# A gated delta-rule layer with feed-forward on one core: the steps written out, the row sums moved, the feed-forward groups paired

**Profile.** One profiled execution on the slowest core, in us unless ns is written; L12 is line 12 of the kernel. 1 busy time (PEld: TensorE's weight loads), 2 busy tenths in 40 slices (PEclk: granted clock), 3 DMA queues, 4 the chain that ended last, 5 costly groups with the idle time before them and its releaser, 6 DMA issues. The chain is left out here.

```text
span 4941.8 us, 254781 instructions
## 1 busy us (share of the span) xinstructions
PE 4206.1 (85%) x111204; PEld 3059.1 (62%) x111204; DVE 3384.7 (68%) x6633; ACT 2204.1 (45%) x5640; POOL 1340.3 (27%) x2070
## 2 busy tenths in 40 slices
PE   5888888888888888888888888888888888886887
PEld 3666666666666666666666666666666666664444
DVE  4777777777777777767777777776777777772322
ACT  3544544445545454444544445444544544542110
POOL 1232232333323223233232323323233232330000
PEclk8999999999999999999999999999999999998988
DMA  1000000000000000000000000000000000001000
GB/s 32 8 9 9 9 9 9 10 6 9 8 9 9 9 9 9 9 6 9 9 8 9 9 9 9 9 9 6 9 8 10 9 9 9 9 5 52 9 9 9
DMA packets 71214, 51.45 MB, mean 10 GB/s; under 512 B 22864, under 2 KB 69072, under 8 KB 69968
## 3 DMA queue, kind: packets, MB, share of 16 engines
q1 hardware_dynamic: 69968, 33.63, 2.5%
HBM read 31.52 MB, written 2.10 MB: 7 GB/s over the span
## 5 line engine op out<-in xcount | busy, mean ns | idle before, releaser
L874 DVE SCALAR_TENSOR_TENSOR conv<-bank,conv_h,conv 128x510 f32<-128x510 f32 (+2 forms) x1152 | 856.6, 744 | 67.5 <-ACT conv L705 22.6
L409 PE MATMUL bank<-hT,w_qkv 128*128 128x512 f32 x1536 | 762.2, 620 | 7.1 <-DVE conv L874 6.2
L941 DVE TENSOR_TENSOR kq<-kq,totals 128x512 f32<-128x512 f32 (+1 forms) x768 | 528.3, 688 | 331.8 <-PE bank L451 331.8
L1077 POOL TENSOR_TENSOR totals<-totals 128x128 f32<-128x128 f32 (+4 forms) x640 | 182.5, 285 | 1899.3 <-PE bank L451 1899.3
L451 PE MATMUL bank<-kq,ksuf 128*32 128x32 f32 x23552 | 560.5, 208 | 112.6 <-issue 107.2
L1081 POOL TENSOR_TENSOR ksuf<-ksuf,totals 128x256 f32<-128x256 f32 (+1 forms) x768 | 530.9, 691 | 111.5 <-PE bank L451 111.2
L451 PEld LDWEIGHTS bank<-kq,ksuf 128*32 128x32 f32 x23552 | 445.4, 117 | 144.1 <-issue 118.4
L730 ACT ACTIVATE Pm_high<-bank 128x256 f32<-128x256 f32 x256 | 97.6, 381 | 957.7 <-PE bank L470 957.7
L962 DVE TENSOR_TENSOR X<-bank,X 128x256 f32<-128x256 f32 x768 | 324.8, 423 | 253.2 <-PE bank L485 223.4
L485 PEld LDWEIGHTS bank<-Pm_low,X 128*32 128x32 f32 x20480 | 241.7, 112 | 404.5 <-issue 332.0
L485 PE MATMUL bank<-Pm_low,X 128*32 128x16 f32 x20480 | 302.8, 186 | 167.7 <-issue 147.5
(11 more groups left out here) (159 smaller groups left out, 8080.9 us busy)
## 6 DMA issues: line engine op xcount, KB each, us to landing
w_qkv<-in_L_attn_wk SPq DMA_DIRECT2D x32, 128.0 KB, 2.3
w_qkv<-in_L_attn_wq SPq DMA_DIRECT2D x32, 128.0 KB, 3.1
w_qkv<-in_L_attn_wv SPq DMA_DIRECT2D x32, 128.0 KB, 3.3
w_o<-in_L_attn_wo SPq DMA_DIRECT2D x32, 128.0 KB, 2.0
w<-in_L_attn_w SPq DMA_DIRECT2D x3, 1024.0 KB, 7.2
y_sb<-in_L_attn_x SPq DMA_DIRECT2D x1, 2048.0 KB, 8.6
f_b<-in_L_attn_f_b SPq DMA_DIRECT2D x32, 64.0 KB, 3.1
g_b<-in_L_attn_g_b SPq DMA_DIRECT2D x32, 64.0 KB, 1.8
```

Source lines behind the costliest of these rows:

```text
L409: mm = pe.matmul(PJ[i % 2][:, :], w_qkv[:, i, k, :], hT[:, k, pair * COLS:(pair + 1) * COLS], start=(k == 0), stop=(k == KD - 1))
L874: op = dve.scalar_tensor_tensor(out=acc[:, :, back:], in0=src[:, :, :S - back], scalar=w, in1=acc[:, :, back:], op0=ALU.mult, op1=ALU.add)
L941: op = dve.tensor_tensor(view, view, tot.unsqueeze(1).unsqueeze(3).to_broadcast([P, 2, r, m]), ALU.mult)
L1077: pool.tensor_tensor(total(q, l + 1), tot[:, :, 0], tot[:, :, 1], ALU.mult).then_inc(total_up, 1)
```

**Starting point.**

- time, median of 3: 4942.7 us (4927.0 to 4955.41)
- profiled execution, own time: 4943.65 us
- its span: 4941.8 us
- PE, busy share of the span: 85%
- PE weight load: 62%
- VectorE: 68%
- ScalarE: 45%
- GpSimd: 27%
- instructions in the span: 254781

**Reference program.**

```python
h = _rmsnorm(x, norm1_w)
q, k, v = (silu(short_conv(h @ w, conv)) for each of q, k, v)      # 4 taps, 32 heads x 128
g = -exp(A_log) * softplus(h @ f_a @ f_b + dt_bias)
beta = sigmoid(h @ b_w)
# per head, over the 256 tokens, with l2-normalised q and k:
St = St * exp(gt)[..., None]
err = einsum('bhk,bhkv->bhv', kt, St)
St = St + bt[..., None, None] * kt[..., None] * (vt - err)[..., None, :]
ot = einsum('bhk,bhkv->bhv', qt, St)
og = o * sigmoid(h @ g_a @ g_b);  og = og * rsqrt(mean(og * og) + EPS)
x1 = x + (og * onorm_w) @ wo
h2 = _rmsnorm(x1, norm2_w)
attn = x1 + silu(h2 @ w1) * (h2 @ w3) @ w2                         # 1024 wide
x = _layernorm(x + attn)
g = (x @ gate_w.T) * gate_s;  u = (x @ up_w.T) * up_s              # 704 wide
x = _layernorm(x + ((silu(g) * u) @ down_w.T) * down_s)
```

**Modification.** It has three parts. The steps are written out one after the other by a plain Python loop in place of the loop on the chip (SyncE, which issues the loads, keeps its own), so that semaphore values and slices are constants. In each slot the row sums come after `inverse_x(4)` and `pairs_level(6)` on TensorE, and what follows them, `norms` on VectorE and `rho` on GpSimd, after the work of level 6. The feed-forward part takes its groups in two pairs without a loop: the two groups of a pair alternate between the stages, tiles have a copy for each of the two, the weight transposes stand between the first down products, and the weight loads have separate semaphores. In the diff a line that is only "..." marks what is left out; removed lines of the feed-forward part can be seen in the kernel above.

```diff
@@ -652,11 +652,11 @@
                 if ahead:
                     decay_projection(g, 2, t)
                     decay_projection(g, 3, t)
-                if front:
-                    sums(t, o)
                 if middle:
                     inverse_x(4, t, q)
                     pairs_level(6, t, q, j)
+                if front:
+                    sums(t, o)
                 if back:
                     outputs(t, j)
                 if middle:
@@ -1038,11 +1038,11 @@
                     decay_x(g, 2)
                     decay_x(g, 3)
                     decay_exp1(g)
-                if front:
-                    norms(t, j)
                 if middle:
                     x_update(4, t, q)
                     level(6, t, q, j)
+                if front:
+                    norms(t, j)
                 if back:
                     dve.wait_ge(o_mm, t)
                     dve.wait_ge(gate_ready, t)
@@ -1102,12 +1102,12 @@
                 if middle:
                     level(4, t, q)
                     level(5, t, q)
+                if middle:
+                    level(6, t, q)
                 if front:
                     pool.wait_ge(sums_ready, t + 2)
                     need(pool, r_ready, t + 1)
                     pool.tensor_tensor(rho[:, :], sk4[:, :], powers[:, 0, 0:CH], ALU.pow).then_inc(rho_ready, 1)
-                if middle:
-                    level(6, t, q)
                 if front:
                     need(pool, u1_mm, t)
                     pool.tensor_tensor(X[:, o, 0, :].rearrange("p (n i) -> p n i", n=CH), eye, wide(gamma[:, o, :]),
@@ -1118,17 +1118,9 @@
 
 def run_slots(eng, slot):
 
-    full = dict(front=True, middle=True, back=True, outp=True)
-    slot(-1, 3, -1, front=True)
-    slot(0, 0, 0, front=True, middle=True)
-    slot(1, 1, 0, front=True, middle=True, back=True)
-    with eng.Fori(0, H - 1) as h:
-        for i in range(PAIRS):
-            slot(PAIRS * h + 2 + i, (2 + i) % PAIRS, h + (2 + i) // PAIRS, ahead=(i == 0), **full)
-    slot(STEPS - 2, 2, H - 1, **full)
-    slot(STEPS - 1, 3, H - 1, middle=True, back=True, outp=True)
-    slot(STEPS, 0, H, back=True, outp=True)
-    slot(STEPS + 1, 1, H, outp=True)
+    for t in range(-1, STEPS + 2):
+        slot(t, t % PAIRS, t // PAIRS, front=t < STEPS - 1, middle=0 <= t < STEPS, back=0 < t <= STEPS, outp=t > 1,
+             ahead=t % PAIRS == 2 and t < STEPS - 2)
 
 
 def feed_forward(nc, ins, out, ctx, bank, y_sb, ident, n2w, powers):
...
@@ -1150,35 +1142,47 @@
     sc = sb("sc", [P, 2, IK])
     half_s = sb("half_s", [P, 2, IK])
     down_s = sb("down_s", [P, KD])
-    xin = sb("xin", [P, CH, D])
+    xin = sb("xin", [P, 2, CH, D])
     sq = sb("f_sq", [P, D])
-    ssq = sb("f_ssq", [P, CH])
-    ms = sb("f_ms", [P, CH])
-    rs = sb("f_rs", [P, CH])
-    h2 = sb("h2", [P, CH, D])
-    hT = sb("f_hT", [P, KD, COLS])
+    ssq = sb("f_ssq", [P, TILES])
+    ms = sb("f_ms", [P, TILES])
+    rs = sb("f_rs", [P, TILES])
+    h2 = sb("h2", [P, 2, CH, D])
+    hT = sb("f_hT", [P, 2, KD, COLS])
     th = sb("f_th", [P, 2, COLS])
     t1 = sb("f_t1", [P, 2, COLS])
-    gT = sb("gT", [P, FK, COLS])
+    gT = sb("gT", [P, 2, FK, COLS])
     res = sb("res", [P, CH, D])
     stats = sb("stats", [P, CH, 6])
     mv = sb("mv", [P, CH, 2])
     var = sb("var", [P, CH])
     rstd = sb("rstd", [P, CH])
-    x2 = sb("x2", [P, CH, D])
-    fin = sb("fin", [P, CH, D])
-
-    w_in, x_in, out_done = sem("f_w_in"), sem("f_x_in"), sem("out_done")
+    x2 = sb("x2", [P, 2, CH, D])
+    fin = sb("fin", [P, 2, CH, D])
+
+    w13_in, w2_in, raw_in, down_in = sem("w13_in"), sem("w2_in"), sem("raw_in"), sem("down_in")
+    x_in = [sem("f_x_in0"), sem("f_x_in1")]
+    out_done = [sem("out_done0"), sem("out_done1")]
     w_turned, w_copied, scales_ready = sem("w_turned"), sem("w_copied"), sem("scales_ready")
     ssq_done, ms_done, rs_done, h2_done = sem("f_ssq_done"), sem("f_ms_done"), sem("f_rs_done"), sem("f_h2_done")
     turned, hT_done = sem("f_turned"), sem("f_hT_done")
     up_mm, tanh_done, gated = sem("up_mm"), sem("f_tanh_done"), sem("gated")
     down_mm, res_done = sem("down_mm"), sem("res_done")
     var_done, rstd_done, ln_done = sem("var_done"), sem("rstd_done"), sem("ln_done")
-    UNITS = FK + IK
+
+    stages = [(phase, 2 * two + i) for two in range(PAIRS // 2) for phase in range(2) for i in range(2)]
+    units = [(FK, IK)[phase] for phase, _ in stages]
+    before = [sum(units[:s]) for s in range(len(stages) + 1)]
+    TURNS = 3 * IK
+
+    def stage(phase, g):
+        return stages.index((phase, g))
 
     def rows(i):
         return P if i < IK - 1 else LASTI
+
+    def width(s, f):
+        return P if stages[s][0] == 0 else rows(f)
 
     xr = ins["L0_attn_x"].rearrange("b (c p) d -> p (b c) d", p=P)
     outr = out.rearrange("b (c p) d -> p (b c) d", p=P)
...
+            def turn_weights(first, last):
+                for n in range(first, last):
+                    i, c = n // IK, n % IK
+                    if n == 0:
+                        pe.wait_ge(raw_in, 16 * 4)
+                        pe.wait_ge(hT_done, 4)
+                    if n == 2 * IK:
+                        pe.wait_ge(scales_ready, 1)
+                    need(pe, w_copied, n - 1)
                     for k in range(KD):
...
+            def turn(s):
+                phase, g = stages[s]
+                if phase == 0:
+                    pe.wait_ge(h2_done, g + 1)
+                else:
+                    pe.wait_ge(ln_done, stage(0, g) + 1)
+                    pe.wait_ge(w_copied, TURNS)
+                src = h2 if phase == 0 else x2
                 for k in range(KD):
...
+            def up(s, first, last):
+                phase, g = stages[s]
+                pe.wait_ge(hT_done, 2 * s + 2)
+                if s == 0:
+                    pe.wait_ge(w13_in, 16 * 2)
+                for f in range(first, last):
+                    m = width(s, f)
+                    need(pe, gated, before[s] + f - 1)
+                    for i in range(2):
+                        w = (w1, w3)[i] if phase == 0 else gate_T[:, i, :, :]
+                        for k in range(KD):
+                            mm = pe.matmul(bank[2 + 2 * i + f % 2][0:m, :], w[:, k, f * P:f * P + m], hT[:, s % 2, k, :],
+                                           start=(k == 0), stop=(k == KD - 1))
+                    mm.then_inc(up_mm, 1)
+
+            def down(s, first, last):
+                phase, g = stages[s]
+                pe.wait_ge(gated, before[s + 1])
+                if s == 0:
+                    pe.wait_ge(w2_in, 16)
+                for n in range(first, last):
+                    if n % 2 == 0:
+                        need(pe, res_done, 2 * s + n // 2 - 1)
+                    for f in range(units[s]):
+                        m = width(s, f)
+                        w = w2 if phase == 0 else down_T
+                        mm = pe.matmul(bank[6 + n // 2][:, (n % 2) * D:(n % 2 + 1) * D], gT[0:m, s % 2, f, n * P:(n + 1) * P],
+                                       w[0:m, f, :], start=(f == 0), stop=(f == units[s] - 1))
+                    if n % 2:
+                        mm.then_inc(down_mm, 1)
+
+            turn(0)
+            turn(1)
+            for two in range(PAIRS // 2):
+                s = 4 * two
+                up(s, 0, FK)
+                up(s + 1, 0, FK)
+                for i in range(2):
+                    for n in range(CH):
+                        if two == 0:
+                            c = CH * i + n
+                            turn_weights(TURNS * c // (2 * CH), TURNS * (c + 1) // (2 * CH))
+                        if i == 1 and n == CH - 1:
+                            turn(s + 2)
+                        down(s + i, n, n + 1)
+                up(s + 2, 0, IK - 2)
+                turn(s + 3)
+                up(s + 2, IK - 2, IK)
+                up(s + 3, 0, IK)
+                down(s + 2, 0, CH)
+                if two == 0:
+                    turn(s + 4)
+                down(s + 3, 0, 2)
+                if two == 0:
+                    turn(s + 5)
+                down(s + 3, 2, CH)
 
...
         @block.scalar
         def _(act):
...
+            def squares(two):
+                for n in range(2 * CH * two, 2 * CH * (two + 1)):
+                    op = act.activation(sq[:, :], y_sb[:, n, :], ACT.Square, accum_out=ssq[:, n:n + 1])
+                    if n % (2 * CH) == 2 * CH - 1:
                         op.then_inc(ssq_done, 1)
                     act.drain()
...
+            def copy_weights():
+                for n in range(TURNS):
+                    act.wait_ge(w_turned, n + 1)
...
+            def copy_hT(s):
+                for k in range(KD):
+                    act.wait_ge(turned, 2 * s + k + 1)
+                    if s > 1:
+                        act.wait_ge(up_mm, before[s - 1])
+                    if stages[s][0] == 0:
```

(252 more changed lines are left out.)

47 lines of the change are left out of this document (2 added, 45 removed).

**Forecast.** The prediction took TensorE to set the recurrent part's pace, with only its idle time left to win. Gains of 100 (return), 60 (row sums, wait values) and 75 us (feed-forward) sum to 235 us, so 4705 us, range 4580 to 4820.

**After the run.** The kernel now needs 8.2% less time.

| | before | after |
|---|---|---|
| time, median of 4 | 4943.0 us (4927.0 to 4955.4) | 4537.5 us (4525.5 to 4550.0) |
| span of the profiled execution | 4941.8 us | 4540.6 us |
| recurrent part, up to | 4485.8 us | 4208.2 us |
| feed-forward part | 456.0 us | 332.4 us |

The ratio is 0.918 (95% interval 0.914 to 0.922), that is 386 to 423 us less. The recurrent part gave 277.6 us and the feed-forward part 123.6 us.

The account below looks back on a forecast made before the run.

Parts of the forecast that it names:

- What is left to win is TensorE's idle time: Recurrent part: TensorE, busy 871.66 us of 1000, sets the pace; only its idle time, some 570 us, can be won.
- The return costs 100 us, counted once for TensorE and VectorE: Loop's return in the recurrent part: waits at L451 (107.2 us) and L838 (86.3 us) are one cost; 100 us gone.
- The other issue gaps should mostly stay, since the instructions still have to arrive: Recurrent part, TensorE: issue gaps other than the return's, such as L485 with 147.5 us, should mostly remain.
- The moved row sums and constant wait values give 60 us: Recurrent part: earlier inverse_x(4) and last level, plus constant wait values, save together 60 us, half a microsecond a step.
- The feed-forward part gives 65 us of idle time and 10 us of lead-in: Feed-forward part: of some 87 us TensorE idle time, interleaved pairs remove about 65; lead-in of 26.7 us loses perhaps 10.
- The other side: a later X holds up the next step, 5085 us: Recurrent part: later row sums delay next X, 2.5 us in 127 steps, 318 us against 175 saved; chance of slower 0.04.

**Why the forecast's direction was right and its size too small.**

The forecast was 4705 us (4580 to 4820), and the kernel took 4537.5 us: 405 us were gained, not 235.

The main cause of the gain is the loop's return. On a second chip, with only the steps written out the kernel went from 4989.9 to 4761.0 us, 229 us less; the feed-forward pairs alone gave 117 us and the moved row sums alone 76 us. The forecast was too small mainly because it summed idle time alone: TensorE's idle time fell by 262 us, not far from the 235 us forecast, and its busy time by another 139 us.

- *What is left to win is TensorE's idle time.* This is the step that failed. It took TensorE's busy time, 87% of the recurrent part, as fixed, and so put the term for faster products at nothing. It measured 139 us: 4206.1 us of busy time became 4066.8 us for the same 111204 products, with the mean granted clock going from 0.942 to 0.978. The busy time before holds products at half the clock; the same eight took 1.97 us right behind a gap and 1.09 us at the full clock. In the recurrent part that is 3.5 of the 8.8 us that a head gained. The 262 us of idle time alone would have made about 4680 us, inside the range.
- *The return costs 100 us, counted once for TensorE and VectorE.* Right as the size of the visible gap: the 30 waits of 3.2 to 3.9 us at TensorE's first product of an iteration went, 106 us, and VectorE's 86.3 us with them. As the price of the return it was less than half of 229 us. With the steps written out alone the recurrent part lost 144 us of idle time and 94 us of busy time. In a loop that returned only after every second head, the 14 heads behind a return took 139.0 us in the mean and those that followed, with the same work, 127.3 us.
- *The other issue gaps should mostly stay, since the instructions still have to arrive.* With the steps written out alone this held: the gaps at the 256-instruction boundaries went from 10.2 to 8.3 us a head, though they moved to other lines (L485's fell from 161.4 to 74.4 us, L422's rose from 40.8 to 65.5 us). After the whole change it did not: they went from 9.3 to 3.9 us a head. Longer waits for data, 5.9 in place of 3.4 us a head, took part of that back.
- *The moved row sums and constant wait values give 60 us.* The size was near by luck. The move alone gave 76 us (61 to 96), but not as idle time: that of a head stayed (19.2 to 18.8 us), because TensorE's wait for ScalarE's copy of X, which the row sums had covered, came out in place of the gap. The gain was 84 us of busy time, the clock going from 0.94 to 0.97. The wait values gave nothing that can be seen: the 127.3 us heads have them in registers.
- *The feed-forward part gives 65 us of idle time and 10 us of lead-in.* The idle time was near, 72 us measured. The lead-in was undersized: 24 us, because the first transposes no longer wait for all weights. Missing were 27 us of work, at a clock of 0.99 in place of 0.85 to 0.91, in groups between which TensorE hardly paused any more. Alone the part gave 117 us, by the traces 124 us.
- *The other side: a later X holds up the next step, 5085 us.* It did not happen. With the move alone in the loop the kernel was 76 us faster; TensorE's idle time at the first inverse product (L466), which needs that X, was 19.7 us in the whole span after and 18.0 us before.

What stays open: a head written out took 131.2 us in the mean against 127.3 us for the second head of the two-head loop, although it has no return at all. The issue gaps of the written-out steps stand at other products in every head, and the two-head loop's at the same ones each time; whether that makes the difference was not tried. So it is not shown either how much of the 11.7 us between the two heads is the return's own and how much lies in where the 256-instruction blocks fall. And no run has the written-out steps and the moved row sums without the pairs, so why the two together removed more of the issue gaps than each alone is not known.

**What to carry to other kernels.**

Price a loop's return by a body of twice the length, not by the gap at the first instruction: here that gap was 4.0 us in the mean, and the head behind it took 11.7 us longer than the next. That is an upper price, for all 30 returns together gave 229 us, some 7.6 us each. Where an engine runs thousands of tiny instructions, look for gaps at a constant distance in instructions; here none of them had a wait for data, which points to the supply of instructions, and moving dense work changed where they hurt. Count busy time at the granted clock that the stretch has, since closing gaps can give back some of the "busy" time too; in this kernel that was about 40% of the gain in the recurrent part.

**What the runs showed of the hardware.**

- TensorE's issue gaps came at one count modulo 256, counted in its recorded operations from the last return: of 181 gaps over 0.5 us in 2500 us of the kernel before, 126 stood there, 18 at the return itself, and the other 37 waited for VectorE or ScalarE. Some 500 blocks of 256 passed in that time, so about one boundary in four showed such a gap.
- A return cost TensorE 3.45 us and VectorE 2.66 us at once (one of the two-head loop), and the head behind it ran at a granted clock of 0.94, the next one at 0.97; in the mean of 14 pairs the first took 139.0 us and the second 127.3 us.
- Taking away 16 of the 30 returns gave 177 us, and writing out all steps only 52 us more (4812.8 to 4761.0 us). Each return less was some five packets less on one of the two instruction queues (316, 238 and 164).
- Eight products that took 1.09 us at a granted clock of 1.00 took 1.97 us at 0.50, right behind a gap of 2.02 us.
